# Order of statistics, roots, copies and additions around a routed-expert layer, and two interleaved output tiles

## The diff under test

On VectorE, the norm tiles 2 and 3 of batch 0 come before the low half of step 9, and the float16 statistics before the routing maxima. On ScalarE, the copies of the up weights come in steps 9 and 10 instead of 7 to 10, behind the copies of the turned tokens; the first routed result is copied ahead of the root; in batch 1 the roots stand between those copies. On TensorE, output tiles 0 and 1 of batch 1 are interleaved: six steps of each, then the last two of each. On GpSimd, batch 0's four residual additions stand behind squares 3 to 6 instead of behind the last; the addition of batch 1's tile 2 goes to VectorE, and its store waits for it there.

```diff
--- before.py
+++ after.py
@@ -626,10 +626,10 @@
             sp_.wait_ge(ffn_used, IC + 8)
             load(moe_w["down"][0][:], down_in.rearrange("(k p) n -> p k n", p=P), ld_moe[2])
             for n in range(NB * NT):
-                if n < NB * NT - 1:
+                if n < NB * NT - 2:
                     sp_.wait_ge(x_done, n + 1)
                 else:
-                    sp_.wait_ge(x_last, 1)
+                    sp_.wait_ge(x_last, n - NB * NT + 3)
                 sp_.dma_start(out[n * P:(n + 1) * P, :], x[:, n, :]).then_inc(x_stored, 16)
             sp_.wait_ge(x_stored, 16 * NB * NT)
 
@@ -988,17 +988,19 @@
                     if i < MI - 1:
                         last.then_inc(moe_used, 1)
 
-                def moe_down_tile(t):
+                def moe_down_tile(t, first, last_i):
                     tok = slice(t * P, (t + 1) * P)
-                    pe.wait_ge(ym_done, t + 1)
-                    for i in range(MI):
+                    if first == 0:
+                        pe.wait_ge(ym_done, t + 1)
+                    for i in range(first, last_i + 1):
                         if t == 0:
                             pe.wait_ge(h2lo_done, MI + i + 1)
                         for n, (v, w) in enumerate(halves(h2_high_of(1, i)[:, tok], h2_low_of(1, i)[:, tok],
                                                           moe_w["down"][1][:, i, :], moe_w["down"][2][:, i, :])):
                             last = pe.matmul(psum[:, t, :], v, w, start=(i == 0 and n == 0),
                                              stop=(i == MI - 1 and n == 2))
-                    last.then_inc(down_done, 1)
+                    if last_i == MI - 1:
+                        last.then_inc(down_done, 1)
 
                 mw_ready(2, KH)
                 for i in range(MI):
@@ -1021,8 +1023,12 @@
                 if b == 0:
                     moe_down(MI - 1)
                 else:
-                    for t in range(NT):
-                        moe_down_tile(t)
+                    moe_down_tile(0, 0, MI - 3)
+                    moe_down_tile(1, 0, MI - 3)
+                    moe_down_tile(0, MI - 2, MI - 1)
+                    moe_down_tile(1, MI - 2, MI - 1)
+                    moe_down_tile(2, 0, MI - 1)
+                    moe_down_tile(3, 0, MI - 1)
 
 
         @block.vector
@@ -1282,12 +1288,6 @@
             unpack(0)
             take_y(NCH - 1)
 
-
-            def ffn_inner(b, i):
-
-                k = b * IC + i
-                ffn_times(b, i)
-                ffn_low(b, i)
 
             def ffn_times(b, i):
 
@@ -1451,7 +1451,11 @@
             low_turned(1, [NT - 1])
 
             for i in range(IC):
-                ffn_inner(1, i)
+                ffn_times(1, i)
+                if i == 9:
+                    norm_tile("moe", 0, 2, xnc)
+                    norm_tile("moe", 0, 3, xnc)
+                ffn_low(1, i)
                 if i == 0:
                     dve.wait_ge(ld_att, 16 * 7)
                     dve.tensor_reduce(wqkv[:, :, 0:DH], wqraw[:], AX.X, ALU.add).then_inc(wq_done, 1)
@@ -1465,8 +1469,6 @@
                     norm_tile("moe", 0, 0, xnc)
                     norm_tile("moe", 0, 1, xnc)
                 if i == 9:
-                    norm_tile("moe", 0, 2, xnc)
-                    norm_tile("moe", 0, 3, xnc)
                     low_moe(0)
 
 
@@ -1519,8 +1521,8 @@
                     dve.tensor_scalar(y, y, mean_of(group, 0), rstd_of(group, 0), ALU.subtract, ALU.mult)\
                         .then_inc(yn_done, 1)
 
+            between(1, 0)
             route(0)
-            between(1, 0)
             between(1, 1)
             between(1, 2)
             for i in range(MI):
@@ -1553,11 +1555,14 @@
                 if t:
                     moe_norm(1, [t - 1])
                 moe_affine(1, [t])
+            def add_last(t):
+                k = NT + t
+                dve.wait_ge(yn_done, k + 1)
+                dve.tensor_tensor(x[:, k, :], x[:, k, :], rt[1][:, t, :], ALU.add).then_inc(x_last, 1)
+
+            add_last(NT - 2)
             moe_norm(1, [NT - 1])
-
-            k = NB * NT - 1
-            dve.wait_ge(yn_done, k + 1)
-            dve.tensor_tensor(x[:, k, :], x[:, k, :], rt[1][:, NT - 1, :], ALU.add).then_inc(x_last, 1)
+            add_last(NT - 1)
 
 
         @block.scalar
@@ -2047,10 +2052,12 @@
                     if i in (3, 4):
                         high_moe_chunk(0, 1, "wr", 2 * (i - 3))
                         high_moe_chunk(0, 1, "wr", 2 * (i - 3) + 1)
-                    if i >= 7:
-                        high_moe_chunk(1, 2, "up", i - 7)
                     if i == 9:
                         high_moe(0)
+                        high_moe_chunk(1, 2, "up", 0)
+                    if i == 10:
+                        for n in range(1, KH):
+                            high_moe_chunk(1, 2, "up", n)
             take16(1)
 
 
@@ -2072,16 +2079,16 @@
             for b in range(NB):
                 wait_work(act, ("lt", b))
                 act.copy(lt[0:NE, :], bank(("lt", b))[0:NE, :]).then_inc(taken_sem(("lt", b)), 1)
-                if b == 0:
-                    root16(1)
-                    act.preload_act_table_set(LOG_EXP)
-                if b:
-                    for t in range(NT):
-                        root(("moei", 0, t), 1)
                 for t in range(NT):
                     item = ("routed", b, t)
                     wait_work(act, item)
                     act.copy(rt[b][:, t, :], bank(item)).then_inc(taken_sem(item), 1)
+                    if b == 0 and t == 0:
+                        root16(1)
+                        act.preload_act_table_set(LOG_EXP)
+                    if b and t < 2:
+                        root(("moei", 0, 2 * t), 1)
+                        root(("moei", 0, 2 * t + 1), 1)
                     if b == 0:
                         high_moe_chunk(2, 3, "down", 2 * t)
                         high_moe_chunk(2, 3, "down", 2 * t + 1)
@@ -2215,9 +2222,9 @@
                     if b == 0 and i < MI - 2:
 
                         low_moe_chunk(3, "down", i + 2)
-                    if b == 1 and i == MI - 1:
-                        add_out(0, range(NT))
-            add_out(1, range(NT - 1))
+                    if b == 1 and 3 <= i < 3 + NT:
+                        add_out(0, [i - 3])
+            add_out(1, range(NT - 2))
 
 
 # ---- launch: one core ----
```

## What the kernel has to compute

```python
x = x + _layernorm(_L0_attn_ref(_layernorm(x), ...))   # state-space scan
x = x + _layernorm(_L0_ffn_ref(_layernorm(x), ...))    # gate, up, silu, down, cast to float16
x = x + _layernorm(_L1_attn_ref(_layernorm(x), ...))   # attention over 16 x 16 per token
x = x + _layernorm(_L1_ffn_ref(_layernorm(x), ...))    # routed experts, below

# _L1_ffn_ref
routing_weights, _ = jax.lax.top_k(hidden_states @ gate_w, 2)
h = jax.nn.relu(hidden_states @ up_w) ** 2
shared_out = h @ down_w
routed_out = (hidden_states @ fc1_w @ expert_w * routing_weights.sum(-1, keepdims=True)) @ fc2_w
return _layernorm(shared_out + routed_out, ln_gamma, ln_beta)
```

## The kernel as it stood

| | |
|---|---|
| time, median of 3 (lowest to highest) | 855.61 us (855.35 to 856.38) |
| profiled execution: time, span | 856.99 us, 855.2 us |
| mean granted TensorE clock | 0.9 of full speed |
| TensorE busy | 697.4 us, 82% |
| VectorE busy | 692.5 us, 81% |
| ScalarE busy | 459.2 us, 54% |
| GpSimd busy | 495.4 us, 58% |

### Its profile

How to read it: one execution, slowest core, us unless ns; L and a number is a source line. 1 busy time by engine, 2 the same in 40 slices (tenths; PEclk the granted TensorE clock), 3 DMA queues, 4 the chain that set the end, 5 groups by cost and what they waited for, 6 DMA issues and landing times. The chain is left out here.

```text
span 855.2 us, 8287 instructions
## 1 busy us (share of the span) xinstructions
PE 697.4 (82%) x2732; PEld 321.5 (38%) x2732; DVE 692.5 (81%) x699; ACT 459.2 (54%) x772; POOL 495.4 (58%) x259
## 2 busy tenths in 40 slices
PE   5989679998696878357539588987999978999894
PEld 4533123332122222011113133433445435787773
DVE  5779899999999999979999989993464655486658
ACT  3556687787547675775554445672343344422331
POOL 1419999989999999999999800300001122330152
PEclk9999779999878989567659889999999989999998
DMA  9223312333426443423325059740130020000011
GB/s 287 46 94 135 123 58 71 119 123 110 168 70 209 136 146 124 136 98 123 103 78 188 0 157 251 208 139 1 24 124 1 18 81 2 1 0 1 1 50 49
DMA packets 40946, 82.40 MB, mean 96 GB/s; under 512 B 6711, under 2 KB 8160, under 8 KB 40648
## 3 DMA queue, kind: packets, MB, share of 16 engines
q1 hardware_dynamic: 40904, 81.87, 30.4%
HBM read 70.65 MB, written 11.21 MB: 96 GB/s over the span
## 5 line engine op out<-in xcount | busy, mean ns | idle before, releaser
L2135 POOL TENSOR_TENSOR dbu<-rep_du,bc 128x1024 f32<-128x1024 f32 x128 | 299.4, 2363 | 2.3 <-ACT rep_du L1832 1.4
L1703 ACT ACTIVATE psum<-rep_dt,aneg 128x512 f32<-128x512 f32 x256 | 166.1, 682 | 125.5 <-DVE hc L1109 105.2
L1098 DVE TENSOR_TENSOR_SCAN psum<-psum,dbu 128x1024 f32<-128x1024 f32 x87 | 198.8, 2285 | 10.2 <-ACT psum L1703 9.6
L881 PE MATMUL psum<-hc,stk 128*32 128x512 f32 x512 | 87.5, 762 | 58.7 <-POOL hc L2144 30.4
L1109 DVE TENSOR_TENSOR hc<-psum,bc 128x1024 f32<-128x1024 f32 x87 | 106.5, 1224 | 3.4 <-PE psum L881 0.4
L2144 POOL TENSOR_TENSOR hc<-hc,bc 128x1024 f32<-128x1024 f32 x41 | 96.6, 2357 | 8.8 <-DVE hc L1098 8.6
L1098 DVE TENSOR_TENSOR_SCAN hc<-psum,dbu 128x1024 f32<-128x1024 f32 x41 | 93.5, 2281 | 4.7 <-PE psum L881 2.8
L658 PE MATMUL psum<-xf_hi,gu_hi 128*128 128x512 f16 x176 | 68.3, 388 | 1.5 <-ACT sg L1977 1.0
L658 PE MATMUL psum<-xf_lo,gu_hi 128*128 128x512 f16 x176 | 68.0, 387 | 0.0
L658 PE MATMUL psum<-xf_hi,gu_lo 128*128 128x512 f16 x176 | 68.0, 386 | 0.0
L2213 POOL TENSOR_TENSOR h<-h 128x512 f32<-128x512 f32 x16 | 18.9, 1178 | 72.9 <-ACT h L2063 72.9
(11 more groups left out here) (256 smaller groups left out, 1451.5 us busy)
## 6 DMA issues: line engine op xcount, KB each, us to landing
rep_dt<-rep_scratch SPq DMA_DIRECT2D x60, 256.0 KB, 3.4
rep_du<-rep_scratch SPq DMA_DIRECT2D x60, 256.0 KB, 4.4
cw<-c_scratch SPq DMA_DIRECT2D x11, 768.0 KB, 8.5
qw<-qgu_in SPq DMA_DIRECT2D x11, 512.0 KB, 5.3
bc<-bc_scratch SPq DMA_DIRECT2D x16, 256.0 KB, 4.5
rep_scratch<-du_t SPq DMA_DIRECT2D x15, 256.0 KB, 2.0
rep_scratch<-dt_t SPq DMA_DIRECT2D x15, 256.0 KB, 2.3
qw<-qd_in SPq DMA_DIRECT2D x11, 256.0 KB, 6.9
```

The costliest lines, as they stand in the source:

```text
L881: last = pe.matmul(y_rows(k), stk[:], hc[:, (i + k // 2) % HCS, k % 2, :], start=False, stop=(s == GN - 1))
L1098: dve.tensor_tensor_scan(h, a, dbu[:, i % DBS].rearrange("p e t -> p (e t)"), 0.0, ALU.mult, ALU.add)\
L1703: last = act.activation(psum[:, 2 * (i % 2) + e, :], rep_dt[:, cc % 2, k, :], ACT.Exp, scale=aneg[:, k, c, n:n + 1])
L2135: pool.tensor_tensor(dbu[:, i % DBS], rep_du[:, cc % 2, k:k + 2, :], bc[:, n, :].unsqueeze(1).broadcast_to([P, 2, L]), ALU.mult).then_inc( ...
```

## Expected

The end of the last 180 us was taken as set in turn by VectorE, TensorE and the routed experts' tail; 5.6 + 4.9 + 0.6 + 0.7 = 11.8 us gave 843.8, called 844.5 us for new collisions, range 840.5 to 849.5.

## Measured

Change in run time: -1.5%.

| | before | changed |
|---|---|---|
| time, median of 4 runs (lowest to highest) | 856.0 us (855.35 to 857.31) | 843.49 us (842.02 to 845.23) |
| ratio, 95% interval | | 0.9847 (0.9828 to 0.9866) |
| profiled execution: time, span | 856.99, 855.2 us | 844.68, 842.8 us |
| busy: TensorE, VectorE, ScalarE, GpSimd | 697.4, 692.5, 459.2, 495.4 us | 692.8, 691.4, 460.0, 493.8 us |

A forecast was written before the change was run, and what follows sets the result against it.

The forecast's parts named there:

- Dense layer: Second batch's dense layers, VectorE carrying the chain: later up-weight copies and earlier normalizations return together 5.6 us.
- the small operations: Four 16-column VectorE operations that took 2.85 us beside GpSimd subtractions: moving the copies later returns about 2.0 us.
- a copy on ScalarE: The ScalarE stretch at 688 us in the dense layers: moving the up-weight copies later returns 1.0 us.
- the last two normalizations: Two VectorE normalizations that took 2.94 us: copies moved later and normalizations ahead of the low half return about 2.6 us.
- Routed copies of batch 0: ScalarE copies the routed result without waiting for the root: TensorE's 3.1 us wait and slow products behind it, 4.9 us.
- Routed copies of batch 1 and the interleaving: TensorE's second wait, offset by tile 0 held back; VectorE's tail saves the idle time before tile 1: 0.6 us.
- a second wait of TensorE behind roots: The second of two places where TensorE waited: worth 2.2 us to TensorE, about cancelled by interleaving tiles 0 and 1.
- what GpSimd's additions do to the squares' cadence: Tail: GpSimd's additions between squares may stretch their cadence, but the interleaved products hide it; no size given.
- The last tiles: Tile 6's addition fills VectorE's idle 0.67 us and a 1.63 us operation falls towards 0.75: 0.7 us after store queueing.
- new collisions: Whole kernel: such sums lose something to new collisions, so 844.5 us was said instead of the summed 843.8.
- its slowest outcome: Four bunched subtractions slow the statistics and hold up the up products, tile 0's delay exposed: 858 us; chance of slower 0.03.

## Afterwards

### Why the prediction was right, and which terms it had wrong

The prediction was 844.5 us, from a sum that gave 843.8; 843.49 us were measured, 0.9847 of the time before. The main cause is that TensorE no longer waits in the last quarter for work that was queued in an unlucky order, nor slows down behind such waits. Counted from an operation ahead of all changes to the last addition, the changed kernel is 13.61 us shorter: 7.31 us from the second batch's dense layer, 4.86 from the routed copies of batch 0, 2.46 from those of batch 1, less 1.93 in the output tiles, plus 0.91 at the end. With the dense part alone put back the kernel took 850.44 us, with the root's order put back 847.28 us.

**Dense layer: forecast 5.6 us, measured 7.31.** The mechanism was right. The prediction said that moving ScalarE's up-weight copies later frees VectorE from GpSimd's subtractions. It did: four small operations went from 2.85 to 0.89 us, two normalizations from 2.94 to 1.00. With the copies back early and only the subtractions held late, the stretch was 1.20 us longer, against 7.32 with all undone, so it is the collision, far more than the copies' own time, that costs. The Trainium skill, in "SBUF — State Buffer", section "Who interferes with whom", says that GpSimd shares its pair of ports with VectorE, and that a VectorE instruction in a mode that uses both of its pairs, which a `tensor_scalar` can enter under conditions, contends with it: whoever issues first holds the pair for the whole instruction, and the other is fully blocked. The rows don't show the mode of these operations, but the trace agrees with the blocking: one of the small operations took 2.33 us instead of 0.29, and their group ended at 679.74 us, with the subtraction beside it over at 679.50.

The forecast was made of 2.0 us for the small operations, 1.0 us for a copy on ScalarE and 2.6 us for the last two normalizations, freed and placed ahead of the low half. They measured 2.02, 0.93 and 2.90 us. In the last, the place was worth little: with that order alone put back VectorE's last product of the layer came only 0.38 us later. What the sum left out is the clock, though it was counted at the next place. Before, the 24 products of step 10 came behind three idle gaps of 0.7, 2.1 and 2.2 us and took 6.76 us, the first of them spaced 0.43 us apart, which is the 1.2 GHz level; the mean granted clock there was 0.77. Behind gaps of 0.3 and 0.9 us they took 5.30 us at 1.00, the 2.4 GHz level. That is 1.46 us, most of the 1.7 above the forecast.

**Routed copies of batch 0: forecast 4.9 us, measured 4.86.** ScalarE had a square root that waited 5 us for statistics, with a copy behind it that TensorE waited for. With the copy ahead of the root, and the statistics ahead of the routing maxima, TensorE doesn't wait. With both orders put back it waited 3.07 us again, and the first relu of batch 0's experts came 4.97 us later and the end 5.03. No run tells the two orders apart. By an estimate from the rows, with only the statistics early the copy would end 42.1 us after the common mark, and TensorE started to wait at 43.4, so either order alone might have removed the wait. The difference between 3.1 and 4.9 us is slower matmuls, for the most part behind the wait: 101 of them, from the dense layer's last product to this relu, were busy 23.87 us before and 22.09 after, at a granted clock of 0.94 and 1.00. That the shift passes whole through the busy stretch behind it was right too.

**Routed copies of batch 1 and the interleaving: forecast 0.6 us net, measured 0.5.** The prediction gave 2.2 us for a second wait of TensorE behind roots; 2.46 were gained. No run put this part back by itself, but from the first relu of batch 0's experts to that of batch 1's it was 70.29 us before, 67.83 changed and 67.8 to 67.9 in the five other runs whose clock stayed up there, each with some other part put back. It said that interleaving output tiles 0 and 1 holds tile 0 back by about as much and saves 0.62 us of idle time before tile 1. Tile 0's sum came 2.55 us later after the first relu of batch 1, and 0.62 us of it were won back before tile 1: 1.93 us lost.

It also said that the interleaved products hide what GpSimd's additions do to the squares' cadence. They do, and more is hidden than it says: undoing one of the two gives little, undoing both a good deal. The additions between the squares stretch their spacing from 2.28 to 2.70 us, so the last low half comes 1.6 us later. With them there, putting the tiles in order gained only 0.3 us of the tail's stretch (51.22 against 51.56); with the additions behind the last square as well it gained 1.9 (49.63). With the tiles in order, then, the additions cost 1.6 us. The interleaving without the additions was not run; in the changed kernel TensorE went without a wait from the up products to the end of tile 0, so it should cost the whole 1.9 by itself, which is argued and not shown.

**The last tiles: forecast 0.7 us, measured 0.91.** The scaling that GpSimd's addition had slowed went from 1.63 to 0.75 us, which is 0.88 of it; the addition on VectorE fits in the wait for the last root and costs nothing. From the last addition to the end of the span the changed kernel took 0.25 us longer in the executions compared, 2.71 against 2.46, about the little that was allowed for stores behind one another; it was 2.70 to 2.79 us in five of the runs with a part put back and 2.47 in one, and no run isolated it.

The prediction took 0.7 us off its sum for new collisions. The one behind its slowest outcome, bunched subtractions that slow the float16 statistics, did not come: they took 2.47 us beside the subtractions and 2.46 without. In the profiled pair the gain behind the common mark was 13.61 us against a sum of 11.8, and the span shows 12.4 of it: the part of the program that nothing touched ran 0.96 us longer in that execution. That part scattered by 2.9 us over eight profiles, so agreement within 0.3 us between the sum and the whole time is partly luck; the stretches are what bears the reasons out.

### What to carry to other kernels

Before pricing an order, list for each engine the instructions that wait long for an input, and ask who is queued behind them: with a copy for TensorE queued behind it, a 0.2 us root whose statistics came late cost 4.9 us. A VectorE row much longer than its siblings is worth looking up on GpSimd's timeline; moving the GpSimd work to a stretch where VectorE is idle returns the difference whole when VectorE is the chain. Price a TensorE wait with the slow matmuls behind it, and test two changes to one tail both together and apart, since they can hide each other.

### What the runs showed of the hardware

The price of a TensorE gap was larger than the gap: 3.08 us of waiting came with 1.8 us of slower matmuls, and three gaps of 0.7 to 2.2 us with 1.5 us. But gaps alone don't decide it: in two kernels with the same gaps of 0.9 and 0.3 us ahead, 44 products took 6.34 us at a granted clock of 1.00 in one and 7.92 us at 0.79 in the other. A VectorE operation on 128x16 elements took 2.33 us instead of 0.29 in a group within which a GpSimd subtraction began. Not every VectorE row is slowed so: three subtractions that read one input from PSUM took 1.89 us beside GpSimd's and 1.88 alone, and four statistics of 128x512 float16 elements 2.47 and 2.46.
